# First attention: later loads of tokens and raw weights, turns and weight foldings in other places

## What was changed

Loads: batches 4 to 7 are loaded after the first stack of keys instead of at the start (`load_last_x`); the raw weights of layer 1 are loaded once the first batch is stacked (`load_second_raw`). Turns: batches 1 to 3 stay in the first body, batches 4 to 7 are normalised, turned and copied in the second, among the first scores of batch 0. Foldings: steps 4 to 10 (layers 1 and 2) move from the first body to the second; steps 18 to 23 (layers 4 and 5) move from behind the last batch's scores to among them, and the sum's last store is issued behind those of the folded weights. GpSimd waits for each group of tokens where it adds them.

```diff
--- before.py
+++ after.py
@@ -213,7 +213,6 @@
             sp.dma_start(w[:], w_dram).then_inc(consts, 16)
             sp.dma_start(rope[:], rope_dram).then_inc(consts, 16)
             load_x(1)
-            load_x(2)
             sp.dma_start(pvec[:], d["pvec"]).then_inc(vec_loaded, 16)
             sp.dma_start(centre[:], d["centre"]).then_inc(vec_loaded, 16)
             sp.wait_ge(ks_set, 1)
@@ -245,6 +244,10 @@
                         src = parts_dram[n, :, i, term[i]].rearrange("(hp z d) n -> z d hp n", z=2, d=GD)
                         sp.dma_start(dst[at:at + GD, n % 3], src[z]).then_inc(stacked[n % 3].sem, 16)
 
+            def load_last_x(n):
+                if n == 0:
+                    load_x(2)
+
             def send_maxima(n, h):
                 if n is None:
                     return
@@ -267,7 +270,7 @@
 
             def body(x_0, x_1, x_2, x_3):
                 send_maxima(x_2, 1); take_maxima(x_2, 1); send_parts(x_0, 0); stack(x_0, 0); send_maxima(x_1, 0); send_parts(x_0, 1)
-                take_maxima(x_1, 0); stack(x_0, 1); store_sum(x_2); store_late(x_2, 0); store_late(x_2, 1)
+                take_maxima(x_1, 0); stack(x_0, 1); load_last_x(x_0); store_late(x_2, 0); store_late(x_2, 1); store_sum(x_2)
 
             bodies(body)
             sp.wait_ge(stored.sem, stored.at(B - 1, 16))
@@ -412,33 +415,44 @@
                 if part != 2:
                     last.then_inc(fold_ready.sem, 1)
 
-            def turn_others(n):
+            def turn_group(n, g):
                 if n != 0:
                     return
-                for b in OTHERS:
+                for b in range(*GROUPS_LN[g]):
                     turn_tokens(b)
 
             turn_tokens(0)
 
             def body(x_0, x_1, x_2, x_3):
                 project(x_0, 0); project(x_0, 1); second(x_2, 1); first(x_2, 31); meet(x_3, 15, 0); first(x_1, 0); second(x_2, 2)
-                meet(x_3, 15, 1); fold(x_3, 18); transposed_maxima(x_2, 1); second(x_2, 3); meet(x_2, 0, 0); fold(x_1, 11)
-                first(x_1, 1); project(x_0, 2); project(x_0, 3); second(x_2, 4); first(x_1, 2); fold(x_1, 12); meet(x_2, 0, 1)
-                fold(x_0, 0); out(x_3, 3); fold(x_3, 19); fold(x_3, 20); fold(x_3, 21); fold(x_3, 22); fold(x_3, 23); second(x_2, 5)
...
-                fold(x_1, 15); first(x_1, 27); meet(x_2, 13, 0); fold(x_1, 16); meet(x_2, 13, 1); second(x_2, 30); first(x_1, 28)
+                meet(x_3, 15, 1); transposed_maxima(x_2, 1); second(x_2, 3); meet(x_2, 0, 0)
+                first(x_1, 1); project(x_0, 2); project(x_0, 3); second(x_2, 4); first(x_1, 2); meet(x_2, 0, 1)
+                fold(x_0, 0); out(x_3, 3)
+                second(x_2, 5)
+                fold(x_0, 1); first(x_1, 3); second(x_2, 6); first(x_1, 4); meet(x_2, 1, 0); fold(x_2, 17); second(x_2, 7)
+                values(x_0)
+                first(x_1, 5); meet(x_2, 1, 1); second(x_2, 8); first(x_1, 6); fold(x_1, 4); meet(x_2, 2, 0); second(x_2, 9)
+                fold(x_0, 2); fold(x_0, 3); turn_group(x_0, 1)
+                first(x_1, 7); fold(x_1, 5); meet(x_2, 2, 1); first(x_1, 8); fold(x_1, 6); second(x_2, 10); meet(x_2, 3, 0)
+                meet(x_2, 3, 1); second(x_2, 11)
+                first(x_1, 9); fold(x_1, 7); out(x_2, 0); fold(x_2, 18); fold(x_2, 19); second(x_2, 12); first(x_1, 10)
+                turn_group(x_1, 2); meet(x_2, 4, 0)
+                second(x_2, 13)
+                first(x_1, 11); meet(x_2, 4, 1); first(x_1, 12); second(x_2, 14)
+                meet(x_2, 5, 0); meet(x_2, 5, 1); fold(x_2, 20); first(x_1, 13); fold(x_1, 8); second(x_2, 15); meet(x_2, 6, 0)
+                first(x_1, 14)
+                fold(x_1, 9); second(x_2, 16)
+                meet(x_2, 6, 1); first(x_1, 15); fold(x_1, 10); second(x_2, 17); meet(x_2, 7, 0); meet(x_2, 7, 1); first(x_1, 16)
+                fold(x_1, 11)
+                second(x_2, 18); first(x_1, 17); meet(x_2, 8, 0); second(x_2, 19); out(x_2, 1); fold(x_2, 21); second(x_2, 20)
+                first(x_1, 18); meet(x_2, 8, 1); transposed_maxima(x_1, 0); second(x_2, 21); first(x_1, 19)
+                meet(x_2, 9, 0); fold(x_2, 22); fold(x_2, 23); second(x_2, 22); first(x_1, 20); meet(x_2, 9, 1)
+                second(x_2, 23); first(x_1, 21); meet(x_2, 10, 0); second(x_2, 24); first(x_1, 22); meet(x_2, 10, 1)
+                second(x_2, 25); first(x_1, 23); fold(x_1, 12); meet(x_2, 11, 0); second(x_2, 26); first(x_1, 24); fold(x_1, 13)
+                meet(x_2, 11, 1); second(x_2, 27)
+                first(x_1, 25); fold(x_1, 14); second(x_2, 28); first(x_1, 26); fold(x_1, 15); meet(x_2, 12, 0)
+                meet(x_2, 12, 1); second(x_2, 29)
+                first(x_1, 27); meet(x_2, 13, 0); fold(x_1, 16); meet(x_2, 13, 1); second(x_2, 30); first(x_1, 28)
                 meet(x_2, 14, 0); second(x_2, 31); first(x_1, 29); meet(x_2, 14, 1); out(x_2, 2); second(x_1, 0); first(x_1, 30)
 
             bodies(body)
@@ -546,19 +560,21 @@
 
             normalise(0)
 
-            def normalise_others(n):
+            def normalise_group(n, g):
                 if n != 0:
                     return
-                clear_values(1, 3, 3)
-                normalise(1)
-                normalise(2)
+                if g == 1:
+                    clear_values(1, 3, 3)
+                normalise(g)
 
             def body(x_0, x_1, x_2, x_3):
                 products(x_0, 0, 1); maxima(x_2, 31); maxima(x_1, 0); negate(x_2, 1); maxima(x_1, 1); products(x_0, 2, 3)
-                maxima(x_1, 2); output(x_3, 3); take_late(x_3, 2); gain_late(x_3, 1); take_late(x_3, 3); take_late(x_3, 4)
-                take_late(x_3, 5); maxima(x_1, 3, 4, 5, 6, 7, 8, 9); output(x_2, 0); normalise_others(x_0)
-                maxima(x_1, 10, 11, 12, 13, 14, 15, 16, 17); output(x_2, 1); maxima(x_1, 18); negate(x_1, 0); maxima(x_1, 19, 20, 21)
-                take_late(x_2, 1); maxima(x_1, 22); gain_late(x_2, 0); maxima(x_1, 23, 24, 25, 26, 27); take_late(x_1, 0)
+                maxima(x_1, 2); output(x_3, 3)
+                maxima(x_1, 3, 4, 5, 6, 7, 8, 9); normalise_group(x_1, 2); take_late(x_2, 1); gain_late(x_2, 0); output(x_2, 0)
+                take_late(x_2, 2); gain_late(x_2, 1); take_late(x_2, 3); normalise_group(x_0, 1)
+                maxima(x_1, 10, 11, 12, 13, 14, 15, 16, 17); output(x_2, 1); take_late(x_2, 4); take_late(x_2, 5); maxima(x_1, 18)
+                negate(x_1, 0); maxima(x_1, 19, 20, 21)
+                maxima(x_1, 22); maxima(x_1, 23, 24, 25, 26, 27); take_late(x_1, 0)
                 maxima(x_1, 28, 29); output(x_2, 2); maxima(x_1, 30)
 
             bodies(body)
@@ -573,7 +589,6 @@
 
             act.wait_ge(consts, 32)
             load_raw(0)
-            load_raw(1)
             act.wait_ge(x_edge, 1)
 
             def copy_x(b):
@@ -647,23 +662,34 @@
                     act.wait_ge(s_ready.sem, s_ready.at(n, at + 1))
                     act.activation(pt[:, quad % 3, at % 4, :], s_ps[:, (64 * n + at) % 3, :], ACT.Exp, scale=float(GD) ** -0.5).then_inc(exp_done.sem, 1)
 
-            def copy_others(n):
+            def copy_group(n, g):
                 if n != 0:
                     return
-                for b in OTHERS:
+                for b in range(*GROUPS_LN[g]):
                     copy_x(b)
 
+            def load_second_raw(n):
+                if n != 0:
+                    return
+                act.wait_ge(stacked[0].sem, stacked[0].at(0, 16 * 4 * len(TERMS)))
+                load_raw(1)
+
             def body(x_0, x_1, x_2, x_3):
-                exponentials(x_2, 3, 4); take(x_3, 3); exponentials(x_2, 5, 6, 7, 8, 9, 10, 11, 12, 13, 14, 15); gain_early(x_0, 0)
-                take_early(x_0, 0); take_early(x_0, 1); take_early(x_0, 2); gain_early(x_0, 1); pass_on(x_0, 0); take_early(x_0, 3)
-                take_early(x_0, 4); take_early(x_0, 5); take_early(x_0, 6); copy_values(x_0)
-                exponentials(x_2, 16, 17, 18, 19, 20, 21); pass_on(x_0, 1); take(x_2, 0)
+                exponentials(x_2, 3, 4); take(x_3, 3); exponentials(x_2, 5, 6, 7, 8, 9, 10, 11, 12, 13, 14, 15)
+                gain_early(x_0, 0); take_early(x_0, 0); copy_values(x_0); take_early(x_0, 1); take_early(x_0, 2)
+                copy_group(x_0, 1)
+                load_second_raw(x_0); pass_on(x_0, 0)
+                gain_early(x_1, 1); take_early(x_1, 3); take_early(x_1, 4); take_early(x_1, 5); pass_on(x_1, 1)
+                copy_group(x_1, 2)
+                gain_early(x_1, 2); take_early(x_1, 6); take_early(x_1, 7); take_early(x_1, 8); pass_on(x_1, 2)
+                gain_early(x_1, 3); take_early(x_1, 9); take_early(x_1, 10); take_early(x_1, 11); pass_on(x_1, 3)
+                exponentials(x_2, 16, 17, 18, 19, 20, 21); take(x_2, 0)
                 exponentials(x_2, 22, 23, 24, 25, 26, 27, 28, 29, 30, 31, 32, 33, 34, 35); take(x_2, 1); exponentials(x_2, 36)
```

(20 more changed lines are left out.)

## What the kernel has to compute

```python
xn = layernorm(x)                                   # x: 8 x 512 x 128
x = x + attn(xn, Wq, Wk, Wv) + layers(xn, ...)

def attn(x, Wq, Wk, Wv):                            # 16 heads of 8 channels
    q, k, v = heads(x @ Wq.T), heads(x @ Wk.T), heads(x @ Wv.T)
    q, k = rope(q), rope(k)
    p = softmax(einsum('bhnd,bhmd->bhnm', q, k) * 8 ** -0.5)
    return merge(einsum('bhnm,bhmd->bhnd', p, v))

def layers(x, ...):
    for i in range(6):
        x = local_attention(shift_tokens(x), Wqkv[i], q_scale[i], k_scale[i], Wo[i]) + x
        x = ffn(shift_tokens(x), ln_g[i], ln_b[i], W1[i], b1[i], W2[i], b2[i]) + x
    return x
```

## The kernel as it stood

| | |
|---|---|
| time, median of 3 runs | 3385.4 us (3383.7 to 3392.08) |
| the profiled execution's own time | 3384.84 us |
| its span | 3383.0 us |
| first part, up to the first load of the second | 485.4 us |
| PE / DVE / ACT / POOL busy over the span | 95% / 84% / 52% / 78% |
| granted TensorE clock, 40 to 60 us | 0.60 |
| the same, 120 to 380 us | 1.00 |

### Profiler output for the unedited kernel

The page is one execution under the profiler, slowest core; times in us unless marked ns, Lnnn a source line. Parts: engine busy times, 40 slices in busy tenths (PEclk is TensorE's granted clock), DMA queues, the critical chain, the costliest instruction groups (busy, mean ns, idle before and its releaser), DMA issues.

```text
span 3383.0 us, 96906 instructions
## 1 busy us (share of the span) xinstructions
PE 3228.3 (95%) x39772; PEld 1496.3 (44%) x39772; DVE 2841.0 (84%) x3719; ACT 1766.0 (52%) x2636; POOL 2647.8 (78%) x1918
## 2 busy tenths in 40 slices
PE   6899976899999999999999999999999999999988
PEld 4333232444444444444444444444444444444443
DVE  6899936888888888888888888888888888888863
ACT  2578853455555555545555555555555555555542
POOL 3223217999899999999999989989989999888961
PEclk7899997999999999999999999999999999999999
DMA  7333122333333333333333333333333333333321
GB/s 215 83 62 65 39 95 70 84 79 80 86 84 92 85 79 78 94 77 92 84 80 86 84 90 86 80 81 89 81 90 85 80 86 82 90 84 79 79 64 53
DMA packets 200487, 283.38 MB, mean 84 GB/s; under 512 B 56561, under 2 KB 82417, under 8 KB 199153
## 3 DMA queue, kind: packets, MB, share of 16 engines
q1 hardware_dynamic: 196304, 262.75, 31.6%
q10 hardware_dynamic: 3744, 14.43, 1.2%
HBM read 44.30 MB, written 19.55 MB: 19 GB/s over the span
## 4 chain that ended last, share of the span: by engine, by line
PE 78%; SPq 2%; POOL 2%; DVE 1%; issue 1%; DMA 1%; ACT 1%; DVEq 0%; POOLq 0%
PE ly_pj_ps L1005 20%; PE ly_to_ps L1081 20%; PE ly_pair_ps L1069 11%; PE ly_pair_ps L1049 9%; PE ly_to_ps L1111 4%; PE ly_pair_ps L1099 4%; PE ly_pair_ps L1103 3%; PE ly_nq_ps L1015 3%; PE ly_pair_ps L1036 2%; SPq L914 1%; PE ly_pair_ps L1089 1%; PE ly_pair_ps L1058 1%; SPq L904 1%; PE ly_pair_ps L1029 1%; DMA ly_kp<-ly_kr 0%
## 5 line engine op out<-in xcount | busy, mean ns | idle before, releaser
L1206 DVE SCALAR_TENSOR_TENSOR ly_prod<-ly_pj_ps,ly_few,ly_tables 128x1024 f32<-128x1024 f32 x768 | 964.9, 1272 | 149.4 <-ACT ly_sq L1403 132.2
L1005 PE MATMUL ly_pj_ps<-ly_xs,ly_wqk 128*128 128x512 f32 x1536 | 802.0, 625 | 30.6 <-DVE ly_prod L1206 14.8
L1081 PE MATMUL ly_to_ps<-ly_u,ly_mvo 128*128 128x512 f32 x1536 | 763.8, 606 | 0.9 <-issue 0.7
L1403 ACT ACTIVATE ly_sq<-ly_pj_ps 128x512 f32<-128x512 f32 x768 | 451.4, 603 | 574.7 <-PE ly_pj_ps L1005 494.1
L1499 POOL TENSOR_TENSOR ly_sq<-ly_sq 128x512 f32<-128x512 f32 x384 | 488.1, 1278 | 119.1 <-ACT ly_sq L1403 118.2
L1503 POOL TENSOR_TENSOR ly_sx<-ly_sx,ly_smax 128x1024 f32<-128x1024 f32 x192 | 365.7, 1905 | 126.0 <-DVE ly_smax L1282 125.5
L1434 ACT COPY ly_u<-ly_pair_ps 128x1024 f32<-128x1024 f32 x384 | 369.4, 1013 | 133.0 <-PE ly_pair_ps L1069 133.0
L1005 PEld LDWEIGHTS ly_pj_ps<-ly_xs,ly_wqk 128*128 128x128 f32 x1536 | 266.8, 192 | 347.7 <-issue 236.9
L1049 PEld LDWEIGHTS ly_pair_ps<-ly_kp,ly_qp 64*32 64x32 f32 x24576 | 277.4, 106 | 281.3 <-issue 242.6
L1081 PEld LDWEIGHTS ly_to_ps<-ly_u,ly_mvo 128*128 128x128 f32 x1536 | 272.6, 190 | 276.2 <-issue 262.9
L1069 PE MATMUL ly_pair_ps<-ly_pt,ly_xt 32*128 32x512 f32 x3072 | 385.3, 615 | 9.5 <-ACT ly_u L1434 6.8
(11 more groups left out here) (125 smaller groups left out, 4232.4 us busy)
## 6 DMA issues: line engine op xcount, KB each, us to landing
ly_qp<-ly_qr SPq DMA_DIRECT2D x1536, 64.0 KB
ly_kp<-ly_kr SPq DMA_DIRECT2D x1536, 64.0 KB, 2.0
ly_xt<-ly_xt SPq DMA_DIRECT2D x48, 192.0 KB
ga_parts_dram<-ga_parts SPq DMA_DIRECT2D x16, 384.0 KB, 2.4
ga_qs<-ga_parts_dram SPq DMA_DIRECT2D x96, 64.0 KB
ga_ks<-ga_parts_dram SPq DMA_DIRECT2D x96, 64.0 KB
ly_wqk<-in_wqk SPq DMA_DIRECT2D x24, 256.0 KB, 3.8
ly_mvo<-mvo_dram SPq DMA_DIRECT2D x24, 256.0 KB, 3.8
```

The costliest lines, as they stand in the source:

```text
L1005: pe.matmul(pj_ps[:, j % 2, :], wqk[:, g, j % TILES, :], xs[:, n % 2, WIN:], start=True, stop=True).then_inc(proj_ready.sem, 1)
L1081: last = pe.matmul(to_ps[:], mvo[:, 4 * (h // 4) + BESIDE[h % 4], :], u[:, :, :, h, :].rearrange("p t c q -> p (t c) q"), start=(h == 0), ...
L1206: dve.scalar_tensor_tensor(prod[:, k], pj_ps[:, j % 2, :].unsqueeze(1).to_broadcast([P, 2, N]), gains[:, n // B, k:k + 1], tables[:, table ...
L1403: act.activation(sq[:, k, :], pj_ps[:, j % 2, :], ACT.Square).then_inc(sq_done.sem, 1)
```

## Timing with the edit

The kernel now needs 0.51% more time.

The changed kernel is slower: 3404.21 us, median of six runs (3396.48 to 3407.58), beside 3384.55 us for the kernel before; the ratio is 1.0051, with a 95% interval of 1.0033 to 1.0069. The forecast was 3382 us, within 3370 to 3393.

The account below looks back on a forecast made before the run. The prediction took VectorE's maxima to set the pace at the front, and TensorE and ScalarE to be nearly full at the end. Front 0, give or take 5 us, and end about 3 us gained gave 3382 us, range 3370 to 3393.

Parts of the forecast that it names:

- The first score 20 us earlier, at 38 to 40 us: Front of the first attention: with less traffic and TensorE work ahead, the first score starts about 20 us before 59.73.
- The normalisation and turns in the score stretch, 11.2 and 3 us: Front, among batch 0's scores: VectorE also normalises batches 4 to 7, 11.2 us; turns waiting for ScalarE add about 3.
- The seven foldings among the scores, 4 to 10 us: Front: seven foldings through one score buffer, packed between scores where VectorE's maxima set the pace, add 4 to 10 us.
- The front's sum of 0, give or take 5: Front of the first attention: the earlier first score is mostly given back by added work, net 0, within 5 us.
- The end, 3 us won: First attention's end: wait before the second part falls from 12.8 to 3.5 us, six moved foldings cost some 7.
- The other side, 3396 us, by the low clock and late raw weights: Front: packed foldings run at low clock and wait for raw weights, losing 14 us; chance of slower 0.11.

Follow-up runs that it names:

- TensorE kept at work: Changed kernel plus 38 unused TensorE products, 28 ahead of the first score, 10 ahead of the turns of batches 4 to 7: 3412.61 us, ratio 1.0085.

## Review

### Why the prediction was wrong

The forecast was no measurable change: at the front 20 us won and about 20 given back, at the end 3 us won. The kernel became slower, 3404.2 us beside 3384.6 (ratio 1.0051, 1.0033 to 1.0069). Two terms of the front's sum failed: the first score came 8.9 us earlier instead of 20, and the foldings among the scores cost about 17 us instead of 4 to 10. The main cause of the measured loss is the work on the tokens of batches 4 to 7, put among the first batch's scores, when it had run while VectorE and TensorE waited for the keys. With the load, the normalisation, the turns and the copies of these tokens put back early, and all else as changed, the kernel took 3386.0 us (ratio 1.0003, 0.9993 to 1.0014). The forecast had this price nearly right; the earlier first score that should have paid for it did not come.

- **The first score 20 us earlier, at 38 to 40 us.** This step failed: it came at 50.84, 8.9 us earlier. The estimate took the other traffic and the work ahead on TensorE for what held the first score up, and left out the keys' own way. Their loads can't be issued before the store ahead of them lands, which takes from 29.75 to 37.33 us, beside the queries' own transfers. With the tokens' work put back early, nearly nothing but the keys moved while they were loaded; even so the twelve loads, issued from 37.07 us, let the first score start only at 48.43: 11.4 us, at 70 GB/s and a DMA share of 0.45. The load of batches 4 to 7, issued right behind the keys, cost about 2 us more: with this load alone put back the first score came 1.8 us sooner, with all of the tokens' work 2.4.
- **The normalisation and turns in the score stretch, 11.2 and 3 us.** Right in mechanism and sum: of 14.4 us between VectorE's maxima 9 and 11 (counted from 0, less the one within), 10.7 are the normalisation and 3.7 the wait at the turns, and with the tokens back 0.81 us is left. But the two don't come out one by one: with load and normalisation put back early and the turns late, 7.2 us of the gap stayed and the kernel took 3394.3 us. By the trace, ScalarE's five transfer issues (3.9 us) then held up the copies of the turns; in the changed kernel they had run beside the normalisation.
- **The seven foldings among the scores, 4 to 10 us.** This step failed too. They and what stands around them lengthened the stretch from the first score to the first exponential by 16.8 us, the rest of its growth from 48.0 to 79.2; with the tokens early it was 64.8 us with these foldings among the scores and 46.9 with them, and the raw weights of layer 1, early: 17.9 more. What failed is that VectorE's maxima set the pace there. With these foldings early VectorE was busy for 83% of the stretch and waited 5.9 us for scores; with them among the scores (tokens early in both) it was busy for 60% and waited 23.5 us, up to 3.1 at one folding, since each folding waits for ScalarE to clear the one buffer. The low granted clock, 0.50 to 0.58 there, may have a part in it: with TensorE kept at work the first third of the stretch took 16.5 us instead of 22.7, though it also started 10 us later. The foldings' move as a whole still costs little, since without it the first score is later: 3386.0 beside 3382.2 us with tokens early, 3404.2 beside 3399.4 with tokens late.
- **The front's sum of 0, give or take 5.** So -20 + 14 + 7 was -8.9 + 14.4 + 16.8 = 22.3 us, the time by which the first exponential and the second part start later in the profile.
- **The end, 3 us won.** About even: with this part alone changed the wait before the second part fell by 10.1 us, the stretch between the last two stores grew by 8.6 (35.48 to 44.12), and the kernel took 3382.2 us (ratio 0.9995, 0.9984 to 1.0005). The mechanism held and the price of the foldings was put low: 2.06 and twice about 3.2 us add up to 8.5, not 7. In four other profiles with this end the stretch grew by 7.2 us.
- **The other side, 3396 us, by the low clock and late raw weights.** The side was right, the reason at most in part. With TensorE kept at work the granted clock was 1.00 from 61 to 90 us, where the changed kernel had 0.50 to 0.58 for the same work; the gap stayed at 14.0 us and the stretch lost 4.9 of its 79.2 us. The trace shows no wait for raw weights in the stretch.

### What to carry to other kernels

Before moving work to a later place, ask which engine waits in the old one and what sets the pace in the new one: the tokens' 11.2 us of VectorE cost nothing while the keys travelled and nearly their full length as one block among the maxima, although VectorE waited some 21 us for scores elsewhere in the same stretch. No run spread the block over those waits. Price an earlier load by what its own path takes, here a store that must land (7 us) and twelve transfers (11.4 us); shortening that wait also takes away the place where other work was hidden. When a gap has two reasons side by side, put back the whole first, then the parts: one part alone can give less than its own length, as the normalisation did here, whose removal took 7.2 us off a gap of 14.4.

### What the runs showed of the hardware

The stacked loads, each into 8 partitions, kept the transfer engines busy for less than half of the time. These are two windows of the kernel with all of the tokens' work put back early; the columns are the window and its length, the busy us of TensorE, its weight loads, VectorE, ScalarE and GpSimd, each with its number of instructions, then the granted clock, the DMA share and GB/s:

```profile
37.00:48.40 11.40, 6.24 (x20) 3.74 (x20) 8.26 (x41) 2.35 (x4) 0.02 (x1) 0.61 0.45 70
48.40:60.00 11.60, 8.10 (x44) 4.20 (x44) 9.64 (x10) 1.88 (x3) 10.75 (x12) 0.85 0.90 318
```

In the first the keys moved nearly alone; in the second, with raw weights and folded weights moving, it was 318 GB/s at a share of 0.90. The Trainium skill, DMA: Bandwidth & Descriptors, section Rules for kernel authors, says that an outermost dimension smaller than 16 confines a DMA to at most that many engines. By that page of the Trainium skill, an estimate is that these loads use at most eight of the 16; the trace agrees with its share of 0.45.

Transfers issued by ScalarE cost its compute time: in the kernel with these tokens loaded and normalised early and only their turns late, five of them kept it from its next copy for 3.9 us (0.33 to 1.28 us each). The Trainium skill, DMA: Bandwidth & Descriptors, section Issuing engines are not separate DMA queues, calls the time to initiate a DMA usually small relative to the DMA itself. The trace agrees (medians of 3.9 to 6.2 us from issue to landing), and still it was the issues that the copies waited for.

TensorE's clock fell while it stood still. In the changed kernel TensorE had stopped at 36.9 us, and from 41.8 to 50.8 us the granted clock was 0.50, the lower level of 1.2 GHz:

```profile
41.80:50.80 9.00, 0.00 (x0) 0.00 (x0) 0.00 (x0) 0.00 (x0) 1.66 (x2) 0.50 1.00 118
```

One folding's 16 products took 2.08 us at 65.6 us, with the clock at 0.50, where they had taken 1.16 at 19 us with the clock at 1.00. The same row shows that a DMA share of 1.00 need not mean much moved: with the tokens' late load and the next batch's store behind the keys it went with 118 GB/s.
